# The second mixture of experts and the second selective scan in one stage, and one more tile of lag in the feed-forward stages

## The chip, the core and the metric

The kernel runs on one core of a Trainium2 chip. The metric is the device time of one execution in microseconds (us), the median of the runs. The engines are TensorE (PE; PEld is its weight load), VectorE (DVE), ScalarE (ACT), GpSimd (POOL) and SyncE (SP, which here only issues DMAs). Each engine takes its own instructions in order; they meet by semaphores, and an instruction waits for those that were put ahead of it.

## What is computed

A residual network of four layers over 1024 tokens (4 x 256) with 256 features; each layer adds a mixer and a feed-forward part, each on a layer norm of x. The diff touches three of the eight parts, those of layers 1 to 3:

```python
# layer 1, feed-forward: 32 experts, 32 null experts, top 8 of 64, at most 128 tokens an expert
scores = softmax(xn @ w_cls.T);  idx = top_k(scores + bias, 8);  w = scores[idx] / sum * 1.5
x = x + (1 + w_null.sum) * sum over experts e < 32 of  w_e * ((silu(g) * u) @ w_down[e]),   g, u = split(xn @ w_gate_up[e])
# layer 2, mixer: a selective scan driven by ctx (4 x 256 x 128); z is the layer norm of x and only gates the result
u = silu(causal_conv4(ctx @ in_proj.T) + b);  dt_lo, B, C = split(x_proj @ u);  d = softplus(dt_proj @ dt_lo + b)
state[n] = state[n] * exp(d * A[n]) + d * u * B[n]   (n < 16 states, along the 256 positions)
x = x + ((sum_n state[n] * C[n] + D * u) * silu(z)).T
# layers 2 and 3, feed-forward: 8-bit activations, ternary weights; layer 2 is gated, with a Hadamard transform ahead of each quantization
x = x + quant(had(silu(gate) * up)) @ w_down     # layer 2
x = x + quant(relu(up) ** 2) @ w_down            # layer 3
```

The scan's inputs come from ctx alone. The mixture's result enters the scan layer only through the gate silu(z) and the residual sum.

## The kernel before

The program runs eight stages one after another (`program`): ssm0, moe0, attn1, moe1, ssm2, ffn2, attn3, ffn3, and then the store. A stage takes its own SBUF tiles and semaphores and holds one instruction list for each engine; a new stage starts when all engines have left the last. x lies in SBUF (`c.X`, 8 tiles of 128 tokens), and all stages share the eight PSUM banks `c.bank`.

**moe1** (printed below). Layer norm, logits, top 8, and for each expert the place of each of its tokens. Then a loop over slots n, in which several experts are in work at once. For expert e: VectorE makes a one-hot matrix (`make_hot`), TensorE multiplies it with token fields (`find`), VectorE turns the result into row numbers (`locate`), GpSimd gathers 128 rows of the normed x from DRAM (`gather`), TensorE transposes them (`turn`), ScalarE copies (`copy_turned`), TensorE multiplies with the gate and up weights (`hide`), ScalarE applies Silu, VectorE multiplies (`gate`), TensorE multiplies with the down weights (`lower`), ScalarE weighs the rows (`weigh`), and GpSimd scatters them, adding, into a copy of x in DRAM (`scatter`). Each scatter waits until the one before it has landed, and `weigh(e)` waits until that of e-2 has. SP loads each expert's weights through four buffers. After the last scatter SP reads x back.

**ssm2** is a call of `ssm_stage`, which also makes ssm0 and stays as it is. Its prologue makes the layer norm (VectorE and GpSimd), u, B and C, d (`magnitudes`, `exponentials`, `add_one`, `logarithm`, `finish_delta`) and sz = silu(z). Then 32 steps, 16 states for each of two halves of 512 positions (two sequences), with 256 channels as two tiles in one instruction. Of a step n: TensorE spreads row n of B over the partitions (`spread_b`), ScalarE copies it out (`copy_b`) and writes the decays exp(d * A) into PSUM (`decays`, two instructions, two pairs of banks that alternate), GpSimd makes d * u * B (`inputs`), VectorE scans, TensorE spreads C (`spread_c`), VectorE weighs (`weigh`), TensorE adds the product into y's banks (`add_state`). VectorE's order is

```python
            for n in range(1, STEPS):
                scan(n)
                if n == STATES + 1:
                    gating(0)
                weigh(n - 1)
                ...
            weigh(STEPS - 1)
            gating(NH - 1)
```

and between steps it also makes the second half's B and C (`take_bc(1)`), `add_one(1)` and `finish_delta(1)`. At the end y * sz is transposed on TensorE and added to x.

**ffn2 and ffn3** are `bitnet_stage`, gated or not. Eight tiles of tokens go through `run_slots`: four slots written out, a hardware loop for tiles 4 to 7, and then the drain slots. Per tile: hidden products on TensorE, activation on ScalarE (`first`, `relu`), in ffn2 the gate on VectorE, a transpose, a product and butterflies (`stages` on GpSimd, the last one on VectorE), in ffn3 a square on GpSimd into one buffer (`act2`); then `integers` on VectorE: the largest magnitude, the scale, the scaled tile `ar` and the clipped integers `aq`; then a transpose, a copy, the down product and `add`.

Of the kernel before, what the change touches and what calls it, by code (L numbers as in the profile page):

```python
# [1019 lines left out]
def moe1_stage(nc, c):  # L1020
# [5 lines left out]
    with Stage(nc, "moe1") as s:  # L1026
        ln = Norm(s)
        EZ = E1 + Z1
        FIELDS = 6
        cls = s.sb("cls", [P, KD, EZ])  # L1030
# [18 lines left out]
        rest = s.sb("rest", [P, NT, E1])  # L1049
# [25 lines left out]
        hidden, silu_done, act_ready = s.sem("hidden"), s.sem("silu_done"), s.sem("act_ready")  # L1075
        lowered, y_ready, scattered = s.sem("lowered"), s.sem("y_ready"), s.sem("scattered")
        x_back = s.sem("x_back")
        block = s.block()
        FIND, TURN, HID = 0, 1, 2
        LAST = E1 - 1  # L1080

        @block.sync
        def _(sp):
            sp.dma_start(cls[:, :, :], c.d["cls1"]).then_inc(consts, 16)
# [22 lines left out]
            for h in range(NH):  # L1107
                sp.dma_start(c.X[:, 4 * h:4 * h + 4, :], sums[:, 4 * h:4 * h + 4, :]).then_inc(x_back, 16)
            sp.wait_ge(x_back, NH * 16)

        @block.tensor
        def _(pe):
            MM = nc.tensor.matmul
            ln.tensor_transposes(nc, pe, c)
            ln.wait_xt(pe)
            pe.wait_ge(consts, 6 * 16)
            for t in range(NT):
                for kt in range(KD):
                    ins = MM(c.bank[:, 4, t * EZ:(t + 1) * EZ], c.XNT[:, kt, t * P:(t + 1) * P],
                             cls[:, kt, :], start=(kt == 0), stop=(kt == KD - 1))  # L1120
            ins.then_inc(logits_in_psum, 1)


            pe.wait_ge(picked_ready, 1)
            for t in range(NT):
                for u in range(t + 1):
                    ins = MM(c.bank[:, 5, t * E1:(t + 1) * E1], (upper if u == t else c.onesb)[:, :],
                             pickedb[:, u, :], start=(u == 0), stop=(u == t))
            ins.then_inc(places_in_psum, 1)

            def find(e):

                if e == 0:
                    pe.wait_ge(fields_ready, 1)
                pe.wait_ge(hot_ready, e + 1)
                wait(pe, row_ready, e - 1)
                at = (e % 2) * 8
                for t in range(NT):
                    ins = MM(c.bank[:, FIND, at:at + FIELDS], hot[:, e % 2, t, :], fields[:, t, e, :], start=(t == 0), stop=(t == NT - 1))
                ins.then_inc(found_in_psum, 1)  # L1140

            def turn(e):

                pe.wait_ge(gathered[e % 4], 16 * (e // 4 + 1))
                wait(pe, xgT_ready, e)
                for kt in range(KD):
                    ins = nc.tensor.transpose(c.bank[:, TURN, kt * P:(kt + 1) * P], xg[:, e % 4, kt * P:(kt + 1) * P], c.ident[:, :])
                ins.then_inc(turned, 1)

            def hide(e):  # L1150
                pe.wait_ge(gu_in[e % 4], 16 * (e // 4 + 1))
                pe.wait_ge(xgT_ready, e + 1)
                wait(pe, act_ready, e - 1)
                for half in range(2):
                    for kt in range(KD):
                        ins = MM(c.bank[:, HID + e % 2, half * P:(half + 1) * P], gu[:, e % 4, kt, half * P:(half + 1) * P],
                                 xgT[:, kt * P:(kt + 1) * P], start=(kt == 0), stop=(kt == KD - 1))
                ins.then_inc(hidden, 1)

            def lower(e):  # L1160
                pe.wait_ge(down_in[e % 4], 16 * (e // 4 + 1))
                pe.wait_ge(act_ready, e + 1)
                wait(pe, y_ready, e - 1)
                MM(c.bank[:, HID + e % 2, DM:2 * DM], act[:, :], down[:, e % 4, :], start=True, stop=True).then_inc(lowered, 1)

            for n in range(E1 + 3):
                if 0 <= n - 2 <= LAST:
                    turn(n - 2)
                if 0 <= n - 3 <= LAST:
                    lower(n - 3)  # L1170
                if n <= LAST:
                    find(n)
                if 0 <= n - 2 <= LAST:
                    hide(n - 2)

        @block.scalar
        def _(a):
            ln.scalar(nc, a)
            ln.scalar_copies(nc, a, c)
            a.wait_ge(centred, 1)  # L1180
            nc.scalar.activation(scores[:, :, :], scores[:, :, :], ACT.Exp).then_inc(exps, 1)

            def copy_turned(e):
                a.wait_ge(turned, e + 1)
                wait(a, hidden, e)
                nc.scalar.copy(xgT[:, :], c.bank[:, TURN, 0:DM]).then_inc(xgT_ready, 1)

            def silu(e):
                a.wait_ge(hidden, e + 1)
                wait(a, act_ready, e)  # L1190
                nc.scalar.activation(gated[:, :], c.bank[:, HID + e % 2, 0:P], ACT.Silu).then_inc(silu_done, 1)

            def weigh(e):
# [3 lines left out]
                nc.scalar.activation(y[:, e % 2, :], c.bank[:, HID + e % 2, DM:2 * DM], ACT.Identity,  # L1197
                                     scale=found[:, e, 1:2]).then_inc(y_ready, 1)

            for n in range(E1 + 3):  # L1200
                if 0 <= n - 2 <= LAST:
                    copy_turned(n - 2)
                if 0 <= n - 3 <= LAST:
                    weigh(n - 3)
                if 0 <= n - 2 <= LAST:
                    silu(n - 2)

        @block.gpsimd
        def _(pool):
            nc.gpsimd.memset(blank[:, :], 0.0).then_inc(blank_set, 1)  # L1210
            pool.wait_ge(consts, 6 * 16)
            for k in range(3):
                ins = nc.gpsimd.tensor_copy(fields[:, :, :, k], token[:, :, k:k + 1].to_broadcast([P, NT, E1]))
            ins.then_inc(token_set, 1)

# [7 lines left out]

# [4 lines left out]

            pool.wait_ge(rows_out, 2 * 16)
            pool.wait_ge(sums_out, 2 * 16)  # L1230
            for n in range(E1 + 3):
                if n <= LAST:
                    gather(n)
                if 0 <= n - 3 <= LAST:
                    scatter(n - 3)

        @block.vector
        def _(v):
            chain = Count(v, v_chain)
            TT, TS = nc.vector.tensor_tensor, nc.vector.tensor_scalar  # L1240
            full = [P, NT, EZ]
            ln.vector(nc, v, chain, c)
            ln.vector_copies(nc, v, c)

            v.wait_ge(logits_in_psum, 1)
            logits = c.bank[:, 4, :].rearrange("p (t e) -> p t e", e=EZ)
            chain.done(nc.vector.tensor_reduce(peak[:, :], logits, AX, ALU.max))
            TT(scores[:, :, :], logits, peak[:, :].unsqueeze(2).to_broadcast(full), ALU.subtract).then_inc(centred, 1)
            v.wait_ge(exps, 1)
# [7 lines left out]
            for t in range(NT):  # L1257
                ins = nc.vector.max(top[:, t, :], biased[:, t, :])
            chain.done(ins)
            for t in range(NT):  # L1260
                ins = nc.vector.match_replace(left[:, t, :], top[:, t, :], biased[:, t, :], -3.0e38)
            chain.done(ins)
            chain.done(TT(picked[:, :, :], left[:, :, :], biased[:, :, :], ALU.not_equal))
            nc.vector.tensor_copy(pickedb[:, :, :], picked[:, :, 0:E1]).then_inc(picked_ready, 1)
# [994 lines left out]
```

## Time and profile before

| | |
|---|---|
| median of 3 runs | 1274.88 us (1272.13 to 1278.96) |
| profiled execution | 1272.56 us, span 1270.7 us |
| mean granted clock of TensorE | 0.847 of 2.4 GHz |
| busy shares of the span | PE 72%, PEld 53%, DVE 72%, ACT 46%, POOL 44% |

The span is the time from the first to the last instruction of the profiled execution. A row of stretches gives each engine's busy time in that stretch, the granted clock (0.50 is 1.2 GHz, 1.00 is 2.4 GHz) and the mean busy share of the 16 DMA engines. In a timeline a row is one instruction or a run of equal ones: start, duration, engine, line, what it writes and reads, and in brackets how long the engine had been idle and what ended that. A matmul row counts the passes that an f32 product is cut into.

### The profile page before, as it was taken

What the parts mean: (1) busy time and instruction counts of PE and PEld (TensorE: products, weight loads), DVE (VectorE), ACT (ScalarE), POOL (GpSimd) and SP (SyncE); (2) the same over time, 40 slices, a digit from 0 to 9 for tenths busy, and PEclk for the clock granted to TensorE, in tenths of its full rate; (3) what the DMA queues carried; (4) which work ended last, traced back from release to release, by engine and by line L of the source; (5) the groups of instructions that cost most, each with busy time, mean ns of one, the idle gap of its engine ahead of it and who ended that gap; (6) DMA issues with size and microseconds to landing.
All of it is one profiled execution on the core that took longest, in us unless ns stands there. A gap on an engine that the chain in (4) does not pass through costs nothing. (4 is left out here: it accounts for less than half of the span.)

```text
span 1270.7 us, 16678 instructions
## 1 busy us (share of the span) xinstructions
PE 919.9 (72%) x4954; PEld 669.8 (53%) x4954; DVE 918.2 (72%) x1611; ACT 589.2 (46%) x1185; POOL 556.3 (44%) x419
## 2 busy tenths in 40 slices
PE   6467667989969999999996276662656774774654
PEld 2122255877858998899885255551212223463422
DVE  6889977888666878888885744430799996576654
ACT  6454426232447778777872122221555532442332
POOL 0776613554445565456431155552065650453022
PEclk8788978999988999999996577666779897886866
DMA  3000051111010000000004066663000000000001
GB/s 86 1 1 0 1 215 37 41 33 41 17 42 26 26 25 12 25 25 19 19 1 131 25 149 139 143 126 70 4 1 0 1 0 9 1 0 5 1 0 34
DMA packets 38465, 48.60 MB, mean 38 GB/s; under 512 B 6464, under 2 KB 31056, under 8 KB 37680
## 3 DMA queue, kind: packets, MB, share of 16 engines
q1 hardware_dynamic: 32272, 39.62, 10.2%
q0 software_dynamic: 6144, 8.39, 4.1%
q8 instruction: 23, 0.38, 0.1%
q14 instruction: 26, 0.21, 0.1%
HBM read 40.40 MB, written 7.60 MB: 38 GB/s over the span
## 5 line engine op out<-in xcount | busy, mean ns | idle before, releaser
L562 POOL TENSOR_TENSOR ssm_dbu<-ssm_du,ssm_b_sb 128x1024 f32<-128x1024 f32 x62 | 147.9, 2387 | 121.5 <-DVE ssm_state L627 59.6
L627 DVE TENSOR_TENSOR_SCAN ssm_state<-bank,ssm_dbu 128x1024 f32<-128x1024 f32 x64 | 146.0, 2282 | 11.0 <-ACT bank L495 6.8
L395 PE MATMUL bank<-ssm_prod,ident 128*128 128x512 f32 x256 | 135.1, 655 | 0.0
L1625 POOL TENSOR_TENSOR attn_k<-attn_kg,attn_rk 128x512 fp32r<-128x512 f32 x32 | 41.3, 1291 | 128.0 <-ACT attn_rk L1535 112.0
L495 ACT ACTIVATE bank<-ssm_delta,ssm_a_neg 128x510 f32<-128x510 f32 x128 | 83.4, 687 | 14.7 <-DVE ssm_state L627 14.7
L505 ACT COPY ssm_b_sb<-bank 128x512 f32<-128x512 f32 x64 | 37.4, 585 | 96.7 <-PE bank L383 72.3
L254 PE MATMUL bank<-moe_xt,moe_w1s 128*128 128x512 f32 x288 | 76.1, 416 | 7.8 <-ACT moe_act L839 7.8
L388 PE MATMUL bank<-ssm_bc,sel 96*128 96x512 bf16 x64 | 26.7, 417 | 73.7 <-DVE ssm_prod L635 73.5
L1226 POOL DMA_INDIRECT sum_rows<-moe_y,moe_row x32 | 50.9, 1591 | 60.8 <-ACT moe_y L1197 52.8
L635 DVE TENSOR_TENSOR ssm_prod<-ssm_state,bank 128x1024 f32<-128x1024 f32 x64 | 76.4, 1194 | 1.0 <-PE bank L388 1.0
L395 PEld LDWEIGHTS bank<-ssm_prod,ident 128*128 128x128 f32 x256 | 54.2, 212 | 40.2 <-issue 36.4
L1555 ACT ACTIVATE attn_probs<-bank,attn_shift,attn_rq 128x256 f32<-128x256 f32 x128 | 71.4, 566 | 4.8 <-DVE attn_shift L1674 3.1
L866 ACT CAST moe_hid<-moe_scaled 128x512 fp32r<-128x512 f32 x48 | 28.4, 620 | 97.1 <-DVE moe_scaled L982 97.1
L254 PEld LDWEIGHTS bank<-moe_w2s,moe_hid 128*128 128x128 f32 x576 | 72.1, 192 | 1.9
L254 PE MATMUL bank<-moe_w2s,moe_hid 128*128 128x256 f32 x576 | 72.8, 283 | 0.0
L254 PEld LDWEIGHTS bank<-moe_xt,moe_w1s 128*128 128x128 f32 x288 | 55.4, 197 | 26.2 <-ACT moe_act L839 14.0
L254 PE MATMUL bank<-attn_wvo,attn_mixed 128*128 128x256 f32 x384 | 65.6, 307 | 4.7 <-DVE attn_mixed L1688 4.2
L388 PEld LDWEIGHTS bank<-ssm_bc,sel 96*128 96x128 bf16 x64 | 6.3, 98 | 116.8 <-DVE ssm_prod L635 116.1
L254 PEld LDWEIGHTS bank<-attn_wvo,attn_mixed 128*128 128x128 f32 x384 | 54.5, 190 | 16.0 <-DVE attn_mixed L1688 8.7
L254 PE MATMUL bank<-attn_k,attn_q 128*128 128x256 f32 x384 | 57.8, 288 | 1.3 <-POOL attn_k L1629 1.3
L1669 DVE TENSOR_REDUCE attn_peak<-bank 128x2 f32<-128x512 f32 x64 | 43.6, 681 | 19.7 <-PE bank L254 19.6
L1696 DVE SCALAR_TENSOR_TENSOR X<-bank,attn_inv,X 128x256 f32<-128x256 f32 x128 | 55.3, 473 | 2.9 <-PE bank L254 2.9
(319 smaller groups left out, 2443.6 us busy)
## 6 DMA issues: line engine op xcount, KB each, us to landing
moe_gu<-in_gu SPq DMA_DIRECT2D x32, 256.0 KB, 2.8
moe_w<-in_w SPq DMA_DIRECT2D x24, 256.0 KB, 2.6
attn_wqkv<-in_wqkv SPq DMA_DIRECT2D x16, 256.0 KB, 2.7
moe_down<-in_down SPq DMA_DIRECT2D x32, 128.0 KB, 2.8
moe_wraw<-in_up SPq DMA_DIRECT2D x2, 1024.0 KB, 12.4
moe_wraw<-in_down SPq DMA_DIRECT2D x2, 1024.0 KB, 14.2
attn_wo<-in_wo SPq DMA_DIRECT2D x16, 128.0 KB, 2.5
X<-in_x SPq DMA_DIRECT2D x2, 512.0 KB, 6.4
```

Source lines behind the costliest of these rows:

```text
L254: ins = nc.tensor.matmul(out, x(i), y(j), start=not into and first and n == 0, stop=into or (last and n == len(terms) - 1), skip_group_che ...
L395: ins = nc.tensor.matmul(c.bank[:, Y + et, :], c.ident[:, :], prod[:, n % 2, et, :], start=False, stop=True, skip_group_check=True)
L495: ins = nc.scalar.activation(two(c.bank[:, 2 * r + et, :])[:, :, 1:L], two(delta[:, et, columns(h)])[:, :, 1:L], ACT.Exp, scale=a_neg[:, e ...
L505: nc.scalar.copy(b_sb[:, n % 2, :], c.bank[:, B0, :]).then_inc(b_copied, 1)
L562: nc.gpsimd.tensor_tensor(dbu[:, r, :, :], du[:, :, columns(h)], b_sb[:, r, :].unsqueeze(1).to_broadcast([P, 2, HALF]), ALU.mult).then_inc ...
L627: nc.vector.tensor_tensor_scan(flat(state[:, n % 3, :, :]), flat(c.bank[:, 2 * r:2 * r + 2, :]), flat(dbu[:, r, :, :]), 0.0, ALU.mult, ALU ...
L635: nc.vector.tensor_tensor(prod[:, n % 2, :, :], state[:, n % 3, :, :], c.bank[:, C0, :].unsqueeze(1).to_broadcast([P, 2, HALF]), ALU.mult) ...
L1226: nc.gpsimd.indirect_dma_start(out=sum_rows, out_offset=bass.IndirectOffsetOnAxis(ap=row[:, e:e + 1], axis=0), in_=y[:, e % 2, :], in_offs ...
L1555: ins = nc.scalar.activation(probs[:, b % 2, t, :], c.bank[:, S0 + b % 2, t * L:(t + 1) * L], ACT.Exp, bias=shift[:, b % 2, t:t + 1], scal ...
L1625: TT(k[:, r, 0, half(h)], kg[:, half(h)], rk[:, half(h)], ALU.mult).then_inc(k_rounded, 1)
L1669: nc.vector.tensor_reduce(peak[:, b % 2, :], c.bank[:, S0 + b % 2, :].rearrange("p (t l) -> p t l", l=L), AX, ALU.max).then_inc(peaked, 1)
L1696: ins = nc.vector.scalar_tensor_tensor(x, c.bank[:, O0 + b % 2, t * DM:(t + 1) * DM], inv[:, b, t:t + 1], x, ALU.mult, ALU.add)
```

## The change

moe1 and ssm2 become one stage, `mixture_and_scan_stage`, and the two feed-forward stages get one more tile of lag.

- The prologues are interleaved on every engine: the taps of the scan, the layer norm for the mixture, the projections, the logits and the softmax. The scan's softplus is `exponentials` with the addition of one on ScalarE.
- In the loop a slot holds step n of the scan and the work of up to four experts, counted from e = n - 3. The decays have one pair of banks in place of two: `decays(n)` waits for scan(n-1). The state has two buffers in place of three. `find` and `hide` have one bank each; `turn` shares its bank with `spread_b`.
- Silu of the expert's gate becomes Tanh on ScalarE and one more VectorE instruction, (tanh(g/2) + 1) * g, with the factor 0.5 in the routing weights.
- The layer norm that gates the scan is made after the loop, when x has come back from DRAM: statistics and shift on VectorE, the root on GpSimd, Silu with scale and bias on ScalarE. The first half's y is kept in SBUF (`y_first`) until then.
- In `bitnet_stage` the scaled tile `ar` is made on ScalarE (`scale_up`), `integers` falls into `measure` and `clip`, `aq` has three buffers, `wide3` and `act2` two, LAG is 4 and 3 in place of 3 and 2, and `run_slots` writes all slots out.

In the cut diff the comments that name an engine or a value are added.

```diff
+            for n in range(1, SLOTS):          # tensor; STEPS = 32, AFTER = 3, LAST = 31, SLOTS = 38
+                e = n - AFTER
+                if is_expert(e - 3):
+                    lower(e - 3)
+                if is_expert(e - 2):
+                    turn(e - 2, min(n + 2, STEPS))
+                    hide(e - 2)
+                if n + 2 < STEPS:
+                    if n + 2 == STATES:
+                        pe.wait_ge(bc_ready, 2)
+                    spread_b(n + 2)
+                if n < STEPS:
+                    spread_c(n)
+                if n == STATES + 1:
+                    pe.wait_ge(y_kept, 1)
+                    start_y(1)
+                if n <= STEPS:
+                    add_state(n - 1)
+                if is_expert(e + 1):
+                    if e + 1 == 0:
+                        pe.wait_ge(fields_ready, 1)
+                    find(e + 1)
...
+            def decays(n):                     # scalar
+                h = n // STATES
+                wait(a, scanned, n)
+                a.wait_ge(delta_ready, h + 1)
...
+                if is_expert(e - 3):
+                    weigh_y(e - 3)
+                if is_expert(e - 2):
+                    copy_turned(e - 2)
+                if n + 1 < STEPS:
+                    decays(n + 1)
+                if is_expert(e - 2):
+                    tanh_of_half(e - 2)
+                if n + 2 < STEPS:
+                    copy_b(n + 2)
+                if n == STATES - 4:
+                    logarithm(1)
+                if n == STATES:
+                    a.wait_ge(summed, STATES)
+                    nc.scalar.copy(y_first[:, :, :], c.bank[:, Y:Y + 2, :]).then_inc(y_kept, 1)
...
+                if is_expert(e - 3):           # gpsimd
+                    scatter(e - 3)
+                if n + 1 < STEPS:
+                    inputs(n + 1)
+                if is_expert(e):
+                    gather(e)
...
+            def gate(e):                       # vector
+                v.wait_ge(hidden, e + 1)
+                v.wait_ge(tanh_done, e + 1)
+                STT(both[:, :], tanh[:, :], 1.0, c.bank[:, HID, 0:P], ALU.add, ALU.mult).then_inc(both_ready, 1)
+                v.wait_ge(both_ready, e + 1)
+                wait(v, lowered, e)
+                TT(act[:, :], both[:, :], c.bank[:, HID, P:2 * P], ALU.mult).then_inc(act_ready, 1)
...
+                if n < STEPS:
+                    scan(n)
+                if n <= STEPS:
+                    weigh(n - 1)
+                if e + 1 == -1:
+                    find_places()
+                if e + 1 == 0:
+                    fill_fields()
+                if is_expert(e):
+                    locate(e)
+                if is_expert(e + 1):
+                    make_hot(e + 1)
+                if is_expert(e - 2):
+                    gate(e - 2)
+                if n == 5:
+                    v.wait_ge(raw_ready, 1)
+                    take_bc(1, raw[:, :])
+                if n == 7:
+                    correct(1)
+                if n == STATES - 3:
+                    finish_delta(1)
...
+            statistics(0)
+            statistics(1)
+            shifts(0)
+            shifts(1)
+            gating(0)
+            gating(1)
+            for b in range(B):
+                add_turned(b)
...
-        LAG = 3 if gated else 2
+        LAG = 4 if gated else 3
+        READY = 2 if gated else 1
...
+            def scale_up(n):                   # scalar, last in its slot: scale_up(n - READY)
+                a.wait_ge(steps, 4 * n + 4)
+                wait(a, aq_ready, n - 1)
+                nc.scalar.activation(ar[:, n % 2, :], wide[3][:, n % 2, :] if gated else act2[:, n % 2, :], ACT.Identity, bias=magic[:, 0:1],
+                                     scale=small[:, n, 2:3]).then_inc(scaled_up, 1)
...
-                if has(LAG - 1):               # vector, after the gates of tile n
-                    integers(n - LAG + 1, (r + LAG - 1) % 2)
+                if has(READY + 1):
+                    clip(n - READY - 1)
+                if has(READY):
+                    measure(n - READY)
                 if has(LAG):
-                    add(n - LAG, (r + LAG) % 2)
+                    add(n - LAG)
```

## Rows read from the trace of the kernel before

**Rows 1.** Stretches: length, then busy time of each engine, clock, DMA share, GB/s.

```profile
680.10:711.00 30.90, 12.14 (x84) 11.08 (x84) 20.65 (x70) 4.57 (x6) 3.45 (x4) 0.50 0.43 135
707.20:717.20 10.00, 1.14 (x36) 1.03 (x36) 9.42 (x20) 0.00 (x0) 0.00 (x0) 0.50 0.01 2
717.20:869.00 151.80, 98.20 (x638) 80.10 (x638) 61.53 (x160) 34.30 (x96) 81.31 (x62) 0.69 0.57 126
869.00:887.10 18.10, 1.19 (x2) 0.50 (x2) 0.03 (x1) 0.47 (x1) 4.40 (x3) 0.50 0.38 80
887.10:924.20 37.10, 21.15 (x32) 6.86 (x32) 26.36 (x53) 22.24 (x30) 2.93 (x3) 0.73 0.04 8
889.70:897.80 8.10, 5.38 (x8) 2.08 (x8) 6.16 (x26) 4.85 (x7) 1.68 (x1) 0.79 0.09 16
924.20:1044.20 120.00, 78.80 (x185) 29.74 (x186) 116.08 (x74) 61.12 (x100) 75.05 (x32) 0.90 0.00 0
1044.20:1051.70 7.50, 5.44 (x25) 2.99 (x23) 4.89 (x7) 0.00 (x0) 0.00 (x0) 1.00 0.00 0
```

**Rows 2.** Waits in the expert loop: us in total, times, longest.

```profile
ACT moe_y L1197 <- DMA sum_rows<-moe_y,moe_row: 72.8, 28, 3.9
```

**Rows 3.** Timeline of GpSimd in the expert loop.

```profile
793.54 1.59 POOL L1226 DMA_INDIRECT sum_rows<-moe_y,moe_row  x1 [1.82 <-ACT moe_y L1197]
795.43 0.99 POOL L1219 DMA_INDIRECT moe_xg<-xn_rows,moe_row  x1 [0.30 <-issue]
798.06 1.59 POOL L1226 DMA_INDIRECT sum_rows<-moe_y,moe_row  x1 [1.64 <-ACT moe_y L1197]
```

**Rows 4.** Timeline of VectorE in the scan loop, two scans.

```profile
1003.97 2.28 DVE L627 TENSOR_TENSOR_SCAN ssm_state<-bank,ssm_dbu 128x1024 f32<-128x1024 f32 x1
...
1007.28 2.28 DVE L627 TENSOR_TENSOR_SCAN ssm_state<-bank,ssm_dbu 128x1024 f32<-128x1024 f32 x1
```

**Rows 5.** Groups by line, 924 to 1043: busy us, mean ns, idle before.

```profile
L562 POOL TENSOR_TENSOR ssm_dbu<-ssm_du,ssm_b_sb 128x1024 f32<-128x1024 f32 x31 | 73.9, 2385 | 64.1 <-DVE ssm_state L627 35.9 <-DVE ssm_du L666 27.9 <-ACT ssm_b_sb L505 0.3
...
L495 ACT ACTIVATE bank<-ssm_delta,ssm_a_neg 128x510 f32<-128x510 f32 x62 | 40.4, 688 | 6.8 <-DVE ssm_state L627 6.8
...
L474 ACT ACT_TABLE_LOAD x1 | 1.3, 1283 | 0.0
```

**Rows 6.** Timeline of GpSimd in ffn3, two squarings.

```profile
1238.97 1.89 POOL L2075 TENSOR_TENSOR ffn_act<-ffn_act 128x1024 f32<-128x1024 f32 x1 [3.72 <-DVE ffn_aq L2144]
1244.49 1.89 POOL L2075 TENSOR_TENSOR ffn_act<-ffn_act 128x1024 f32<-128x1024 f32 x1 [3.63 <-DVE ffn_aq L2144]
```

**Rows 7.** Timeline of VectorE in ffn2, first gate of two tiles.

```profile
1121.20 0.73 DVE L2122 SCALAR_TENSOR_TENSOR ffn_act<-bank,ffn_back_w,ffn_unit 128x512 f32<-128x512 f32 x1
...
1130.94 0.74 DVE L2122 SCALAR_TENSOR_TENSOR ffn_act<-bank,ffn_back_w,ffn_unit 128x512 f32<-128x512 f32 x1
```

**Rows 8.** Groups by line, 711 to 870.

```profile
L1279 DVE TENSOR_TENSOR moe_hot<-moe_iota,moe_place 128x1024 bf16<-128x1024 f32 x32 | 39.0, 1218 | 0.0
...
L1197 ACT ACTIVATE moe_y<-bank,moe_found 128x256 f32<-128x256 f32 x31 | 14.7, 473 | 73.5 <-DMA sum_rows<-moe_y,moe_row 68.9 <-PE bank L1164 4.6
```

**Rows 9.** Two lines over the span: shortest, median, longest in ns.

```profile
L562 POOL TENSOR_TENSOR ssm_dbu<-ssm_du,ssm_b_sb x62: 2338/2354/3307, 30.5 to 1036.2; 128x1024 f32<-128x1024 f32 x62
...
L985 DVE TENSOR_TENSOR moe_hid<-moe_scaled,moe_hid x48: 683/693/1251, 204.9 to 353.5; 128x512 fp32r<-128x512 f32 x48
```

**Rows 10.** Timeline of TensorE: the logits, and two lowering products.

```profile
691.82 7.06 PE L1119 MATMUL bank<-moe_cls,XNT 128*128 128x64 f32 x32 [0.72 <-issue]
...
794.31 1.06 PE L1164 MATMUL bank<-moe_down,moe_act 128*128 128x256 f32 x2
...
798.75 0.60 PE L1164 MATMUL bank<-moe_down,moe_act 128*128 128x256 f32 x2
```

**Rows 11.** Scaling in ffn2 and clipping in both: shortest, median, longest in ns.

```profile
L2143 DVE TENSOR_SCALAR ffn_ar<-ffn_wide,ffn_small x8: 752/1240/1731, 1098.9 to 1164.1; 128x1024 f32<-128x1024 f32 x8
...
L2144 DVE TENSOR_SCALAR ffn_aq<-ffn_ar x16: 693/694/1637, 1099.8 to 1260.3; 128x1024 bf16<-128x1024 f32 x16
```

More of the change, by code:

```diff
@@ L1162, in lower @@
                 pe.wait_ge(act_ready, e + 1)
[L1163 to L1174, printed above, removed]
+                MM(c.bank[:, HID, DM:2 * DM], act[:, :], down[:, e % 4, :], start=True, stop=True).then_inc(lowered, 1)
@@ new lines, in _ @@
+            ins.then_inc(logits_in_psum, 1)
+            pe.wait_ge(diag_ready, 2)
+            pe.wait_ge(relu_ready, 2)
+            start_y(0)
+            spread_b(1)
+            pe.wait_ge(raw_ready, 1)
+            pe.wait_ge(dlo_ready, 2)
+            spread_c(0)
+            spread_b(2)
+            pe.wait_ge(picked_ready, 1)
+            for t in range(NT):
+                for u in range(t + 1):
+                    ins = MM(c.bank[:, HID, t * E1:(t + 1) * E1], (upper if u == t else c.onesb)[:, :],
+                             pickedb[:, u, :], start=(u == 0), stop=(u == t))
@@ L1183, in copy_turned, with copy_b @@
+            def copy_b(n):
+                a.wait_ge(b_in_psum, n + 1)
+                if n >= 2:
+                    a.wait_ge(first_dbu, 1)
+                    wait(a, dbu_ready, n - 2)
+                nc.scalar.copy(b_sb[:, n % 2, :], c.bank[:, B0, :]).then_inc(b_copied, 1)
             def copy_turned(e):
@@ new lines, in _ @@
+            ln.vector_statistics(nc, v, chain, c)
+            v.wait_ge(w_in, 3 * 16)
+            for et in range(2):
+                other_taps(0, et)
+            ln.vector_tiles(nc, v, c)
+            other_taps(1, 0)
+            take_low(0)
+            other_taps(1, 1)
+            take_bc(0, c.bank[0:REPS * 32, B0, :])
+            take_low(1)
+            copy_turned_xn(0)
+            for et in range(2):
+                TS(diagD[:, et, :], c.ident[:, :], cols[:, 2, et:et + 1], None, ALU.mult).then_inc(diag_ready, 1)
@@ L1277, in make_hot @@
-            def make_hot(e):
-                wait(v, found_in_psum, e - 1)
-                TT(hot[:, e % 2, :, :], iota[:, :].unsqueeze(1).to_broadcast([P, NT, P]),
-                   place[:, :, e:e + 1].to_broadcast([P, NT, P]), ALU.is_equal).then_inc(hot_ready, 1)
-            make_hot(0)
-            chain.done(TT(weight[:, :, :], weight[:, :, :], total[:, :].unsqueeze(2).to_broadcast(full), ALU.mult))
-            chain.done(nc.vector.tensor_reduce(null[:, :], weight[:, :, E1:EZ], AX, ALU.add))
@@ L1306, in gate @@
-            def gate(e):
-                v.wait_ge(silu_done, e + 1)
-                wait(v, lowered, e)
-                TT(act[:, :], gated[:, :], c.bank[:, HID + e % 2, P:2 * P], ALU.mult).then_inc(act_ready, 1)
-            for n in range(E1 + 3):
-                if n <= LAST:
-                    locate(n)
-                if n + 1 <= LAST:
-                    make_hot(n + 1)
-                if 0 <= n - 2 <= LAST:
-                    gate(n - 2)
+            scan(0)
+            pick()
@@ new lines, in statistics @@
+            def statistics(h):
+                t = slice(4 * h, 4 * h + 4)
+                v.wait_ge(x_back[h], 16)
+                for k in range(4 * h, 4 * h + 4):
+                    ins = nc.vector.bn_stats(stats[:, k, :], c.X[:, k, :])
+                chain.done(ins)
+                for k in range(4 * h, 4 * h + 4):
+                    ins = nc.vector.bn_aggr(mv[:, k, :], stats[:, k, :])
+                chain.done(ins)
+                TS(var[:, t], mv[:, t, 1], LN_EPS, None, ALU.add).then_inc(var_ready, 1)
```

593 lines of the change are left out of this document (427 added, 166 removed).

## The prediction

> **What bounds the kernel now.** I read the stretches first, since one share of busy time over 1270.7 us would mix nine stages. The mixture (680.1 to 887.1) and the second scan (887.1 to 1051.7) take 371.6 us one after the other, and each leaves an engine to the other [rows 1]: in the expert loop VectorE is busy 61.5 of 151.8 us, in the scan loop 116.1 of 120.0.
>
> The expert loop's time comes from the waits: 28 of 32 experts wait on ScalarE for the accumulating scatter of an earlier expert [rows 2]. On GpSimd two scatters start 4.52 us apart, and of that the engine works 1.59 + 0.99 us [rows 3]; 151.8/32 gives 4.75 us an expert. It is a chain through DMA that no engine fills. The scan loop is VectorE's: a step every 3.31 us [rows 4], scan plus weighing, while GpSimd (2.39 us a step) and ScalarE (two decays of 0.69) wait for it [rows 5]. So one stage has a latency chain, the other a full engine: that is why putting one over the other can pay.
>
> The feed-forward stages are chains too. In the last one two squarings on GpSimd start 5.52 us apart for 1.89 us of work [rows 6]: the squared tile has one buffer, and the next squaring waits until VectorE has reduced, scaled and clipped the last. In the gated one a slot is 9.74 us [rows 7].
>
> **The change, part by part: the slot of the merged loop.** 38 slots (n from 0; 1 to 37 run in the loop), each a scan step and a stage of four experts. Full slots are 5 to 31: 27.
>
> VectorE's work in one: scan and weighing 3.31 [rows 4], one expert 61.5/32 = 1.92 [rows 1], and one product more (the gate is now two instructions on 128x128, the second after the first): an estimate of 0.35 from the 1.92 for five instructions of which one is 1.22 [rows 8]. D = 5.58 us.
>
> GpSimd: scatter 1.59, gather 0.99 with 0.30 ahead of each [rows 3], input product 2.35 [rows 9]: 5.53 us.
>
> TensorE: 98.2/32 us an expert at 0.69 of its clock and 78.8/32 a step at 0.90 [rows 1], so 2.12 + 2.22 = 4.3 us at full clock, 8.7 at half, 1.2 GHz.
>
> ScalarE: weighing 0.47, two decays 1.38, three short copies, under 3.5 us. The single decay bank makes decays(n+1) wait for scan(n); that is 1.4 us beside 3.3 us of VectorE's other work, so it costs nothing as long as the expert's work stands there; in slots 1 to 4, too.
>
> A chain crosses the queues. GpSimd's order is scatter, inputs(n+1), gather. The scatter waits for ScalarE's weighed result, that for the lowered product on TensorE, that for the gate at the end of VectorE's previous slot; and scan(n+1) waits for inputs(n+1), queued behind the scatter. From gate to scan: 0.60 [rows 10], 0.47 [rows 8], a lead of the indirect DMA of 0.3 to 0.7 (estimate: 0.30 is the gather's), 1.59, 2.35 and five hand-overs of about 0.06: A = 5.6 to 6.0. It reaches from the end of slot n-1 to the start of slot n+1, so where A is longer than D two slots take A + D: a period of 5.6 to 5.8.
>
> A second ring stays inside: the hidden products now have one bank and wait until the expert before is weighed. Gate, lowering 0.6, weighing 0.47, copy 0.4, hidden products 1.2 (the 2.12 of an expert less the rest), and Tanh, which stands behind decays(n+1) on ScalarE and so behind scan(n): ready 4.0 us into the slot, where VectorE reaches the gate at 5.0. It costs nothing while TensorE is at full clock; at 1.2 GHz it is ready at about 4.5, still in time. On SP six weight loads go ahead of the mixture's constants, under 3 us, and the logits need those some 25 us later: nothing.
>
> Then the shared port. The one-hot compare (two SBUF inputs, 1.22 us) arrives about 3.8 us into the slot, when the input product runs on GpSimd (3.5 to 5.8). No row shows these two together. Near rows: the input product is 2.35 in the median and 3.31 where it began beside a two-input VectorE product, and such a product on VectorE goes from 0.69 to 1.25 beside GpSimd's [rows 9]. So +0.95 on A or +0.56 on D: 6.1 to 6.4. Bounds of the period: 5.6 (no contact) and 7.7 (the compare waits for the rest of the input product, 2 us more on D). I take 6.4, nearest to the row of the same instruction.
>
> The Trainium skill has a rule against this slot: SBUF — State Buffer, "Who interferes with whom", says that a VectorE instruction with two SBUF inputs and a GpSimd instruction that reads SBUF exclude each other for the whole instruction. By it the slot would be 7.7 us and the total 1225. The trace agrees where VectorE began first and not fully where GpSimd did: there VectorE lost 0.56 [rows 9].
>
> The gate uses Tanh in place of Silu, between Exp instructions. No row shows Tanh; two table loads of 1.28 us [rows 5] per slot would be the upper bound, none the lower. ScalarE has 2.9 us of slack in a 6.4 us slot, but the chain gate to gate has under 1 us, so the bound is some +1.6 us a slot. I take none. The Trainium skill (ScalarE: Activation LUTs, "Table sets: the hidden batching unit") lists tanh in the set of exp, which gives none too.
>
> **The rest of the stage.** Prologue: VectorE's work is 20.65 + 26.36 [rows 1], less the second layer norm, which moves behind the loop (6.16), less the 3.5 of the placing that lie ahead of 711 and move to slot 1, plus the first scan (2.2, the 3.31 less the weighing): about 39. Ahead of the logits VectorE waits for TensorE: 7.06 us at a granted clock of 0.50, which is 1.2 GHz [rows 10], 5 of them uncovered, and for taps and projections about 4. 48 us (44 if the clock is high by then).
>
> Slots 1 to 4: 3.31 each, the placing and fields (9.4) [rows 1], two experts' locating and compares: 26.6. Work of the scan stage that stood between steps (120.0 - 32 x 3.31 = 14) stays but for the gating and an addition: 10.5. Six scatters are left after slot 31: 1.5, five times 4.75, then last landing and reload, 9.4 by the 18.1 of the loop's end [rows 1] less two scatters: 34.7. Then, exposed now, statistics, root, Silu, gating, transposes, addition: the 8.1 of the norm and the 7.5 of the old end [rows 1] overlap in halves; I take 11.5.
>
> Sum: 48 + 26.6 + 27 x 6.4 + 10.5 + 34.7 + 11.5 = 304.1, against 371.6: -67.5 us.
>
> **Feed-forward stages.** In the last one the squared tile is doubled and the scaling goes to ScalarE. VectorE's part of a tile is 5.52 - 1.89 = 3.63 us, less the scaling 0.75, plus the addition, some 0.5: 3.4, or 4.3 when the clip meets the squaring (0.69 against 1.64 [rows 11]); I take 4.0. Seven tiles x 1.5 = 10.5 saved; one hand-over more at the end is 0.4. In the gated one the scaling (0.75 to 1.73 [rows 11]) leaves VectorE, but ScalarE now scales tile n-2 after VectorE has measured it and before it copies and activates for the next gate: a ring of two 512-wide and three 1024-wide passes on ScalarE (0.69 and about 1.1, an estimate from 0.473 for 256 and 0.688 for 510 elements [rows 5, 8]), gate, clip and measurement (0.75 + 0.7 to 1.64 + 3.3): 9.1 to 10.1, so nearly the old 9.74. I count 0.3 a slot over five slots, and 2.4 at the drain, where transform(7) no longer queues behind integers that are late: -4. The unrolled loops cost nothing that a row shows. Both: -14.5, bounds -8 and -22.
>
> The sum goes against the profiled execution: 1272.56 us, 1.86 of it outside its span and 2.3 below the median of 1274.88. 1272.6 - 67.5 - 14.5 = 1190.6; I say 1190.
>
> **The rivals.**
> 1. Slots of about 5.7 us: no contact on the port. 27 x 0.7 = 19 less, and a better prologue: 1165. For it: the ring closes at 5.6 to 5.8. Against: the two instructions overlap in my schedule. 0.17.
> 2. Slots near 7.7 us: the port excludes, or Tanh loads tables, or the stages simply add (4.75 + 3.31 = 8.1). 27 x 1.3 to 1.7 = 35 to 46 more: 1225 to 1236. For it: the 3.31 row [rows 9]. 0.2.
> 3. TensorE at 1.2 GHz through the loop: 8.7 us a slot, +62, 1252. Against: it would then be always busy, and the scan loop, busy 66%, had 0.90 [rows 1]. 0.03.
> 4. Slower than before: the indirect DMAs on GpSimd stretch, since VectorE is now busy beside them, and the input product, and so the scan, queues behind them. It must take 82/27 = 3 us more a slot, 9.4 us, before the gain is gone. Rows give at most 1 us (gather and scatter 2.6 us together [rows 3]). At 4 us: 1298. 0.03.
> 5. The overlap isn't had at all: some queue's order makes slots as long as both loops, and the reload exposes more: about the time before. 0.02.
>
> **How the numbers follow.** The forecast has 0.55 and its own range is 1172 to 1208. The range given goes from rival 1's lower bounds (5.6 a slot, feed-forward -22) to rival 2: 1154 to 1238. A measurement tells 0.5% (6 us) from no change; faster holds the forecast and rivals 1 to 3: 0.95; slower 0.03; same 0.02.
>
> **What would show it.** After: one stage of about 304 us in place of two of 371.6; scans in the middle of it 6.4 us apart, the compare 1.2 to 1.8 us, input products 2.35 to 3.3; squarings 4.0 us apart; gated slots 9.4. VectorE should be the busiest engine in the loop, with GpSimd close. I am wrong if scans are over 7.5 us apart, if table loads stand between Tanh and Exp, or if the gap from the last scatter to the next stage is much over 21 us.

## The result, and the profile after

The changed kernel takes 1221.6 us (median; 1216.3 to 1224.4), the kernel before 1275.3: ratio 0.957 (95% interval 0.953 to 0.962), 54 us faster. The forecast was 1190, so two thirds of the gain were had. The profiled execution took 1223.4 us, its span 1221.4.

The merged stage by stretches (the view that answers to [rows 1]; columns as there): prologue to the second scan, slots 1 to 4, slots 5 to 31, what is left of the experts with the reload, the gating.

```profile
683.20:733.10 49.90, 31.31 (x80) 16.85 (x80) 38.55 (x86) 27.26 (x39) 9.59 (x8) 0.64 0.29 89
733.10:763.10 30.00, 16.32 (x75) 6.71 (x76) 29.28 (x36) 7.25 (x12) 9.71 (x5) 0.61 0.01 5
763.10:969.00 205.90, 145.54 (x708) 83.12 (x707) 198.87 (x227) 76.39 (x161) 152.77 (x80) 0.86 0.38 85
969.00:1002.70 33.70, 15.32 (x91) 10.96 (x89) 7.79 (x23) 6.88 (x17) 14.07 (x11) 0.74 0.40 82
1002.70:1015.20 12.50, 3.93 (x16) 3.14 (x16) 9.20 (x28) 4.04 (x8) 2.05 (x2) 0.50 0.06 21
```

332.0 us, where the two stages of before took 371.6. The third line looks like a VectorE bound, busy 198.9 of 205.9 us. One slot of it on the timeline shows what this busy time is (VectorE, GpSimd and ScalarE's weighing, from the end of one gate to the scan behind the next):

```profile
941.51 0.29 DVE L1582 TENSOR_TENSOR mix_act<-mix_both,bank 128x128 f32<-128x128 f32 x1
941.72 2.28 DVE L1549 TENSOR_TENSOR_SCAN mix_state<-bank,mix_dbu 128x1024 f32<-128x1024 f32 x1
942.65 0.47 ACT L1393 ACTIVATE mix_y<-bank,mix_found 128x256 f32<-128x256 f32 x1 [3.92 <-PE bank L1255]
943.40 1.59 POOL L1479 DMA_INDIRECT sum_rows<-mix_y,mix_row  x1 [1.25 <-ACT mix_y L1393]
943.92 1.19 DVE L1556 TENSOR_TENSOR mix_prod<-mix_state,bank 128x1024 f32<-128x1024 f32 x1
944.47 2.92 POOL L1467 TENSOR_TENSOR mix_dbu<-mix_du,mix_b_sb 128x1024 f32<-128x1024 f32 x1
945.03 0.16 DVE L1571 TENSOR_REDUCE mix_found<-bank 128x2 f32<-128x6 f32 x1
945.22 0.21 DVE L1572 TENSOR_SCALAR mix_spare<-mix_found,mix_own 128x1 f32<-128x1 f32 x1
945.47 1.94 DVE L1573 SCALAR_TENSOR_TENSOR mix_row<-mix_found,mix_spare 128x1 uint32<-128x1 f32 x1
947.33 1.21 DVE L1561 TENSOR_TENSOR mix_hot<-mix_iota,mix_place 128x1024 bf16<-128x1024 f32 x1
947.68 1.74 POOL L1473 DMA_INDIRECT mix_xg<-xn_rows,mix_row  x1 [0.30 <-DVE mix_row L1573]
948.47 0.28 DVE L1579 SCALAR_TENSOR_TENSOR mix_both<-mix_tanh,bank 128x128 f32<-128x128 f32 x1
948.78 0.29 DVE L1582 TENSOR_TENSOR mix_act<-mix_both,bank 128x128 f32<-128x128 f32 x1
948.98 2.28 DVE L1549 TENSOR_TENSOR_SCAN mix_state<-bank,mix_dbu 128x1024 f32<-128x1024 f32 x1
```

The slot is 7.26 us. `mix_row`, one element a partition, takes 1.94 us and ends at 947.41, when GpSimd's product ends (947.39). (The product's record begins before the scatter's ends, at 944.99; from there to its end are 2.4 us, the usual length of it.) In slot 31, which has no product to issue, the same instruction takes 0.16 and the slot, from scan to the next weighing, 5.48 us:

```profile
963.52 2.28 DVE L1549 TENSOR_TENSOR_SCAN mix_state<-bank,mix_dbu 128x1024 f32<-128x1024 f32 x1
...
967.27 0.16 DVE L1573 SCALAR_TENSOR_TENSOR mix_row<-mix_found,mix_spare 128x1 uint32<-128x1 f32 x1
...
969.00 1.21 DVE L1556 TENSOR_TENSOR mix_prod<-mix_state,bank 128x1024 f32<-128x1024 f32 x1
```

5.48 and a hold of 1.78, the time that `mix_row` stands without working, make the 7.26. A held instruction is counted as busy, so no wait shows it: in the loop VectorE's idle time before scans is 2.7 us in all.

The feed-forward stages are 115.8 and 64.1 us long, where they took 118.8 and 73.5. The answers to [rows 6] and [rows 7], two late squarings of the last stage and three gates of the gated one (the first of a tile):

```profile
1199.81 1.89 POOL L2483 TENSOR_TENSOR ffn_act<-ffn_act 128x1024 f32<-128x1024 f32 x1 [2.53 <-ACT ffn_act L2423]
1203.73 1.89 POOL L2483 TENSOR_TENSOR ffn_act<-ffn_act 128x1024 f32<-128x1024 f32 x1 [2.03 <-ACT ffn_act L2423]
```

```profile
1065.97 0.75 DVE L2527 SCALAR_TENSOR_TENSOR ffn_act<-bank,ffn_back_w,ffn_unit 128x512 f32<-128x512 f32 x1 [2.54 <-ACT ffn_unit L2416]
...
1075.14 0.75 DVE L2527 SCALAR_TENSOR_TENSOR ffn_act<-bank,ffn_back_w,ffn_unit 128x512 f32<-128x512 f32 x1 [2.54 <-ACT ffn_unit L2416]
...
1083.83 0.75 DVE L2527 SCALAR_TENSOR_TENSOR ffn_act<-bank,ffn_back_w,ffn_unit 128x512 f32<-128x512 f32 x1 [2.15 <-ACT ffn_unit L2416]
```

### The profile page after: what moved, and what is told of

Same layout as the page of the kernel before. It is cut to its first block and busy times, and to the rows that moved or that the text cites. A ratio compares the mean times of both kernels' runs of the same rounds, so it can differ in the third digit from the quotient of the medians.

```text
span 1221.4 us, 16561 instructions
## 1 busy us (share of the span) xinstructions
PE 915.2 (75%) x4944; PEld 662.2 (54%) x4954; DVE 948.2 (78%) x1620; ACT 605.6 (50%) x1206; POOL 573.4 (47%) x423
## 5 line engine op out<-in xcount | busy, mean ns | idle before, releaser
L1467 POOL TENSOR_TENSOR mix_dbu<-mix_du,mix_b_sb 128x1024 f32<-128x1024 f32 x31 | 87.2, 2813 | 44.9 <-ACT mix_b_sb L1377 41.8
L562 POOL TENSOR_TENSOR ssm_dbu<-ssm_du,ssm_b_sb 128x1024 f32<-128x1024 f32 x31 | 73.1, 2359 | 60.1 <-ACT ssm_b_sb L505 37.1
L627 DVE TENSOR_TENSOR_SCAN ssm_state<-bank,ssm_dbu 128x1024 f32<-128x1024 f32 x32 | 73.1, 2286 | 10.3 <-ACT bank L495 7.7
L1479 POOL DMA_INDIRECT sum_rows<-mix_y,mix_row x32 | 54.5, 1704 | 52.5 <-ACT mix_y L1393 38.4
L1224 PE MATMUL bank<-mix_prod,ident 128*128 128x512 f32 x128 | 75.8, 724 | 0.0
L1549 DVE TENSOR_TENSOR_SCAN mix_state<-bank,mix_dbu 128x1024 f32<-128x1024 f32 x32 | 73.1, 2283 | 2.8 <-POOL mix_dbu L1467 2.7
L395 PE MATMUL bank<-ssm_prod,ident 128*128 128x512 f32 x128 | 70.3, 679 | 0.0
L1368 ACT ACTIVATE bank<-mix_delta,mix_a_neg 128x510 f32<-128x510 f32 x64 | 41.6, 682 | 53.9 <-DVE mix_state L1549 53.8
L1473 POOL DMA_INDIRECT mix_xg<-xn_rows,mix_row x32 | 52.8, 1651 | 23.9 <-DVE mix_row L1573 22.7
L1248 PE MATMUL bank<-mix_xgT,mix_gu 128*128 128x128 f32 x256 | 42.9, 320 | 20.2 <-ACT mix_xgT L1382 20.2
## 6 DMA issues: line engine op xcount, KB each, us to landing
moe_wraw<-in_down SPq DMA_DIRECT2D x2, 1024.0 KB, 14.5
```

What stands on the lines that cost most here:

```text
L395: ins = nc.tensor.matmul(c.bank[:, Y + et, :], c.ident[:, :], prod[:, n % 2, et, :], start=False, stop=True, skip_group_check=True)
L562: nc.gpsimd.tensor_tensor(dbu[:, r, :, :], du[:, :, columns(h)], b_sb[:, r, :].unsqueeze(1).to_broadcast([P, 2, HALF]), ALU.mult).then_inc ...
L627: nc.vector.tensor_tensor_scan(flat(state[:, n % 3, :, :]), flat(c.bank[:, 2 * r:2 * r + 2, :]), flat(dbu[:, r, :, :]), 0.0, ALU.mult, ALU ...
L1224: ins = MM(c.bank[:, Y + et, :], c.ident[:, :], prod[:, n % 2, et, :], start=False, stop=True, skip_group_check=True)
L1248: ins = MM(c.bank[:, HID, half * P:(half + 1) * P], gu[:, e % 4, kt, half * P:(half + 1) * P], xgT[:, kt * P:(kt + 1) * P], start=(kt == 0 ...
L1467: nc.gpsimd.tensor_tensor(dbu[:, r, :, :], du[:, :, columns(h)], b_sb[:, r, :].unsqueeze(1).to_broadcast([P, 2, HALF]), ALU.mult).then_inc ...
```

## The experiments

The theory: a VectorE instruction with two SBUF inputs that arrives during GpSimd's input product is held to the product's end, whatever its own size. The slot is then a ring: gate, lowering, weighing, scatter, product, the held instruction, compare, gate. In the slot shown, one gate ends at 941.80, the weighing at 943.12, the scatter at 944.99, the product at 947.39, `mix_row` at 947.41, the compare at 948.54 and the next gate at 949.07: one turn is 7.27 us. The rivals: `mix_row` is slow by itself; VectorE's own work is the bound; TensorE's clock; a hold that doesn't ask for the kind of inputs.

The rival of the clock needs no further run. The slots that begin at 890.21 and 897.47 both take 7.26 us, at granted clocks of 1.00 and 0.76, so a low clock doesn't make the steady slot. Some slots are longer: behind those at 838.26, 859.78 and 912.00, with clocks of 0.50, 0.77 and 0.59, the lowering comes late and the next slot takes 8.71, 8.26 and 7.91. That the clock is the reason there isn't shown.

**The two parts apart.** One kernel with the merged stage and the feed-forward functions of before, one with the old stages and the new functions.

> The merged stage of the changed kernel with the feed-forward stages of the kernel before. By the two traces the feed-forward stages gained 3.0 + 9.4 us: total 1234 us. By the forecast's 14.5: 1236. Rival (the traces' split is blurred by the clock and the gain lies in the merged stage alone): 1222 to 1227.

> The kernel before with the feed-forward stages of the changed one and nothing else. By the two traces 1275 - 12.4 = 1263 us, ratio 0.990. Rival (the gain of the feed-forward stages is had only behind the merged stage): 1273 to 1277. Together with the run that keeps the old feed-forward stages it tells whether the two parts of the change add up: -12 and -41 to -54.

Measured: 1235.6 us with the old feed-forward stages, ratio 0.968 [0.965, 0.971], so 41 us for the merged stage; 1258.6 with the new ones alone, 0.985 [0.982, 0.988], so 18 us. The second lies 4 us below the 1263 expected (its four runs take 1257.1 to 1263.2). The sum, 59, is near the 54 of both. The feed-forward part is worth 14 to 18 us: the rivals fall, and what is missing from the forecast lies in the merged stage.

**One input for `mix_row`.**

```
-STT(row[:, e:e+1], found[:, e, 0:1], float(N), spare[:, e:e+1], ALU.add, ALU.add)
+TS(row[:, e:e+1], found[:, e, 0:1], float(N), spare[:, e:e+1], ALU.add, ALU.add)
```

> The last instruction of locate, mix_row, takes the second column as a scalar operand, so that it has one tensor input in place of two. Theory (a VectorE instruction with two SBUF inputs that arrives while GpSimd's input product runs is held to the product's end, whatever its size): mix_row falls from 1.94 to about 0.2 us, the one-hot compare behind it is held in its place and reads about 3.0 us in place of 1.21, and the slot stays at 7.0 to 7.3 us; total 1215 to 1223 us. Rival (mix_row itself is slow there, through its uint32 output or the gather that waits for it): the compare stays at 1.21, the slot falls to 5.5 to 5.8 us, total about 1175 to 1190.

Measured: 1220.6 us, ratio 0.956 [0.954, 0.959], no gain. Three lines of its timeline:

```profile
931.31 2.91 POOL L1467 TENSOR_TENSOR mix_dbu<-mix_du,mix_b_sb 128x1024 f32<-128x1024 f32 x1
...
932.31 0.21 DVE L1573 TENSOR_SCALAR mix_row<-mix_found,mix_spare 128x1 uint32<-128x1 f32 x1
932.44 2.88 DVE L1561 TENSOR_TENSOR mix_hot<-mix_iota,mix_place 128x1024 bf16<-128x1024 f32 x1
```

The hold passed to the next instruction with two SBUF inputs: the compare ends 1.1 us after the product (934.22), and the slot is 7.20 us. `mix_row` wasn't slow by itself.

**More work for VectorE.** Two reductions of 0.69 us ahead of `locate`.

```
 if is_expert(e):
+    for k in range(2):
+        nc.vector.tensor_reduce(pad[:, 2 * e + k, :], scores[:, :, :], AX, ALU.add)
     locate(e)
```

> The changed kernel with 1.4 us of extra VectorE work in each expert's slot: two reductions of 512 elements with one SBUF input (0.69 each), ahead of locate; nothing reads their result. Theory (the slot is a ring that closes through GpSimd's product, and VectorE stands held for 1.8 us of it): the extra work goes into the hold, mix_row reads about 0.5 in place of 1.94, the steady slot stays at 7.2 to 7.5 us, and only the first slots, which are not held, grow; total 1222 to 1235. Rival (VectorE is busy for all of the slot, so it is the bound): the slot is 8.7 us, 32 x 1.4 = 45 more, total about 1266.

Measured: 1228.4 us, 7 more and not 45. Late scans stand 7.26 to 7.32 us apart (one 7.70), nearly as without the extra work; it went into the hold:

```profile
932.92 2.91 POOL L1468 TENSOR_TENSOR mix_dbu<-mix_du,mix_b_sb 128x1024 f32<-128x1024 f32 x1
933.47 1.27 DVE L1665 TENSOR_REDUCE mix_pad<-mix_scores 128x8 f32<-128x512 f32 x2
...
935.10 0.76 DVE L1574 SCALAR_TENSOR_TENSOR mix_row<-mix_found,mix_spare 128x1 uint32<-128x1 f32 x1
```

`mix_row` again ends with the product (935.86 and 935.83), but came later. So the engine that is busy 97% of the loop isn't its bound.

**The product ahead of the scatter.**

```
+if n + 1 < STEPS:
+    inputs(n + 1)
 if is_expert(e - 3):
     scatter(e - 3)
-if n + 1 < STEPS:
-    inputs(n + 1)
```

> GpSimd issues the input product of the next step ahead of the scatter-add, not behind it. Theory (slot = ring gate, lowering, weighing, scatter, product, held VectorE instruction, compare, gate): the product runs in the first 2.4 us of the slot beside the scan, which has one SBUF input, mix_row is 0.16 us, the slot falls from 7.27 to between 5.5 (VectorE's own work) and 6.3 us (GpSimd's product 2.35, scatter 1.6, gather 1.74 and leads of 0.6); total 1178 to 1197 us. Rival (the slot is set by TensorE at its granted clock or by VectorE's own work): slot 7.0 or more, total 1213 to 1225. Second rival (the scatter, now later, becomes the thing that holds mix_row or the compare): mix_row 0.16 but the compare or the row over 2 us beside an indirect DMA, slot 6.5 to 7.3.

Measured: 1185.1 us, ratio 0.927 [0.920, 0.933], 36 below the changed kernel. A slot of 6.32 us in its timeline:

```profile
910.34 2.46 POOL L1479 DMA_INDIRECT sum_rows<-mix_y,mix_row  x1 [0.17 <-issue]
...
913.11 1.00 POOL L1473 DMA_INDIRECT mix_xg<-xn_rows,mix_row  x1 [0.30 <-issue]
...
914.13 2.37 POOL L1467 TENSOR_TENSOR mix_dbu<-mix_du,mix_b_sb 128x1024 f32<-128x1024 f32 x1
...
915.52 1.00 DVE L1573 SCALAR_TENSOR_TENSOR mix_row<-mix_found,mix_spare 128x1 uint32<-128x1 f32 x1
916.45 1.21 DVE L1561 TENSOR_TENSOR mix_hot<-mix_iota,mix_place 128x1024 bf16<-128x1024 f32 x1
916.67 2.46 POOL L1479 DMA_INDIRECT sum_rows<-mix_y,mix_row  x1 [0.17 <-issue]
```

GpSimd is now without a gap (0.17 + 2.46 + 0.30 + 1.00 + 2.37 = 6.30), at the upper end of what was expected, and for a reason the theory had not priced: the scatter, issued 0.22 us after the compare began, takes 2.46 in place of 1.59. The product slid late again, and `mix_row` still loses 0.84.

**No second SBUF input.** `mix_row` as above, and the row of token numbers copied once to a free part of a PSUM bank, from which the compare reads it; all queues in their old order, then with the product first as well.

```
-TT(hot[:, e % 2, :, :], iota[:, :].unsqueeze(1).to_broadcast([P, NT, P]),
+TT(hot[:, e % 2, :, :], c.bank[:, M, 2 * P:3 * P].unsqueeze(1).to_broadcast([P, NT, P]),
    place[:, :, e:e + 1].to_broadcast([P, NT, P]), ALU.is_equal)
```

> The order of every queue as in the changed kernel. mix_row with one tensor input, as before, and the one-hot compare reads the row of token numbers from PSUM (copied there once), so that neither has two SBUF inputs. Theory (both were held for their second SBUF input): product 2.35, compare 1.21 without a hold, gather about 1.0; the slot falls to the larger of VectorE's own 5.5 us and half of (ring gate to scan 5.6 + 5.5), so 5.5 to 5.8; total 1163 to 1182. Rival (VectorE is held by GpSimd's product whatever its inputs): slot 6.9 to 7.3, total 1210 to 1222. Second rival (GpSimd is the next bound through its indirect DMAs): about 6.3, total 1183 to 1192.

> Both edits: GpSimd issues the input product ahead of the scatter, and neither mix_row nor the compare has two SBUF inputs. Theory: scatter 1.6 in place of 2.46, product 2.35, gather 1.0, GpSimd about 5.5 us a slot and VectorE 5.5; slot 5.5 to 5.7, total 1160 to 1178, and no more than 5 us below the run without contact in the old order, since VectorE's own work is the bound of both. Rival (the scatter-adds, which must land one after another, are the next bound): slot 6 or more, total above 1182.

Measured: 1181.2 us, ratio 0.927 [0.924, 0.930], and 1182.4, 0.927 [0.924, 0.930]. Rows of the first:

```profile
906.34 2.92 POOL L1467 TENSOR_TENSOR mix_dbu<-mix_du,mix_b_sb 128x1024 f32<-128x1024 f32 x1
...
907.40 0.21 DVE L1573 TENSOR_SCALAR mix_row<-mix_found,mix_spare 128x1 uint32<-128x1 f32 x1
...
907.53 1.22 DVE L1561 TENSOR_TENSOR mix_hot<-bank,mix_place 128x1024 bf16<-128x1024 f32 x1
...
909.42 1.00 POOL L1473 DMA_INDIRECT mix_xg<-xn_rows,mix_row  x1 [0.16 <-issue]
...
910.87 1.60 POOL L1479 DMA_INDIRECT sum_rows<-mix_y,mix_row  x1 [0.44 <-ACT mix_y L1393]
```

The compare runs at its own 1.22 in the middle of the product, gather and scatter at 1.00 and 1.60, and the late slots are 5.6 to 5.9 us: the bound of the forecast without contact. The gain over the changed kernel is 40 us, from two lines and one copy. With the product first the late scans stand 5.53 us apart; the totals can't be told apart, and the 1182.4 lies 4 us above what was expected of it, though the slots of 6 us or more that its rival asked for aren't there. With the product first VectorE's own work (5.48) is nearly all of the slot. In the old order five scans between 800 and 930 us still wait for the product, 2.2 us in all. That VectorE's work is now the bound is read from these traces; no run tests it. TensorE is busy 94.5 of 120 us there (800 to 920, old order), at a granted clock of 0.99.

**The compare moved instead.** `mix_row` with one input, the next expert's compare right behind the scan.

```
 scan(n)
+make_hot(e + 1)
 weigh(n - 1)
 locate(e)
-make_hot(e + 1)
```

The conditions on e are left out here; the first compare stays behind `fill_fields`.

> mix_row with one tensor input, and VectorE makes the next expert's compare right behind the scan, ahead of the weighing; GpSimd's order as in the changed kernel. Theory (what matters is only that no two-input instruction arrives during the product): the compare runs beside the scatter, which is stretched by up to 0.9 us, product and row run freely; slot 5.6 to 6.5, total 1172 to 1195. Rival (the order of VectorE's work is of no weight, GpSimd's chain sets 7.27): slot 7.0 or more, total 1213 to 1223.

Measured: 1255.0 us, ratio 0.984 [0.980, 0.987], 33 above the changed kernel: the expectation failed.

```profile
942.95 1.60 POOL L1479 DMA_INDIRECT sum_rows<-mix_y,mix_row  x1 [0.30 <-issue]
943.79 4.24 DVE L1561 TENSOR_TENSOR mix_hot<-mix_iota,mix_place 128x1024 bf16<-128x1024 f32 x1
944.02 2.91 POOL L1467 TENSOR_TENSOR mix_dbu<-mix_du,mix_b_sb 128x1024 f32<-128x1024 f32 x1
...
952.35 1.20 DVE L1561 TENSOR_TENSOR mix_hot<-mix_iota,mix_place 128x1024 bf16<-128x1024 f32 x1
```

The compare arrived while the scatter was running, was held by it and then by the product behind it (3 us in all), and the weighing, the row and the gate stood behind the compare. Late slots are 8.6 to 9.1 us. The hold is only in every second slot, though. In the next one the compare takes 1.20 (952.35), and VectorE waits 1.12 us for Tanh and 1.83 for GpSimd's product instead: behind the held compare the weighing and TensorE's additions of it come late, and the lowering, which stands behind those additions, starts only at 953.28. So the 33 us are the price of the whole order, not of the hold alone. The theory of the hold stands; that the scatter would give way to the compare was wrong. In these runs it gives way only where the compare began first, as in the run with the product ahead of the scatter.

**One-input compares.** Eight instructions in place of one.

```
-TT(hot[:, e % 2, :, :], iota..., place..., ALU.is_equal)
+for t in range(NT):
+    TS(hot[:, e % 2, t, :], iota[:, :], place[:, t, e:e + 1], None, ALU.is_equal)
```

> The queues' order of the changed kernel, mix_row with one tensor input, and the one-hot compare as eight instructions of 128 elements, each with one SBUF tensor (the token numbers) and the place as a scalar per partition. It asks which instructions are held. If only a second SBUF tensor input makes VectorE wait for GpSimd's product: no hold, eight times about 0.2 in place of 1.21, slot 5.8 to 6.2 us, total 1186 to 1200. If one-input tensor-scalar instructions between SBUF tiles are held too, as the changed kernel's mix_total of 8 elements was (1.82 us, ending with the product of 737.36 to 739.70): the first of the eight is held to the product's end, slot 7.2 to 7.8 us, total 1217 to 1236.

Measured: 1230.2 us, ratio 0.965 [0.961, 0.968].

```profile
936.12 2.92 POOL L1467 TENSOR_TENSOR mix_dbu<-mix_du,mix_b_sb 128x1024 f32<-128x1024 f32 x1
...
936.98 3.53 DVE L1562 TENSOR_SCALAR mix_hot<-mix_iota,mix_place 128x128 bf16<-128x128 f32 x8
```

The eight take 3.53 us and end 1.5 us after the product's end (939.04); in slot 31, which has no product, they take 1.65 (975.23). So they are held, though with one SBUF tensor each, and most late slots are 7.57 us, as the second alternative had it. It isn't the number of inputs alone that decides. One-input tensor-scalar instructions of 8 and of 128 elements between SBUF tiles are held, those of one element (`mix_spare`, `mix_row`) aren't.

## Why the forecast came out as it did

Of the 33 us between the 1190.6 worked out and the 1223.4 profiled, by the terms of the sum:

- **Slots 5 to 31, forecast 172.8: the step that failed.** They take 205.9 less 13.9 of the scan's extra work, 192.0 or 7.1 each. VectorE's own 5.58 was right (5.48). The contact was foreseen and mis-sized, and in the wrong place: `mix_row` is the first instruction with two SBUF inputs behind the weighing, and it loses 1.78, not the compare 0.56. Which of the two is held hardly matters: with the compare in its place the slot is 7.20. Of the 44 us above 27 times 5.48, the holds on `mix_row` make 39.8 (20 of 27 slots, 2.0 us on the mean), and VectorE's waits for the product and Tanh 4.0. The bound of 7.7, by a compare held to the product's end, was the right mechanism. I chose the near row of a two-input product (0.69 to 1.25 [rows 9]) as if the contact had a price. It was the rest of the other instruction, and there GpSimd's instructions last 0.74 us without contact, so no hold could be longer. That the hold is such a rest is shown by the run with extra work, where it shrinks by what is put ahead of it. The near row, in the kernel before, shows it too:

```profile
325.94 0.73 POOL L892 TENSOR_TENSOR moe_w2s<-moe_w,moe_one 128x256 fp32r<-128x256 f32 x1 [1.31 <-PE bank L254]
325.97 1.24 DVE L985 TENSOR_TENSOR moe_hid<-moe_scaled,moe_hid 128x512 fp32r<-128x512 f32 x1 [0.16 <-ACT moe_hid L866]
```

VectorE came 0.03 us after GpSimd and ended 0.54 after it: it was held to GpSimd's end. The prediction took this 0.56 for a hold that is less than full; that reading was wrong. Its 6.4 doesn't follow from its own prices either: 0.95 more on A makes (A + D) / 2 from 6.1 to 6.3, 0.56 more on D makes 6.1, and only both at once reach 6.4.

- **Rival 2 thus came true in its first form** (the port excludes), for less than its full price: 1221.6 where it said 1225 to 1236. The Trainium skill's rule (SBUF — State Buffer, "Who interferes with whom": the one that starts first has the shared ports for its whole instruction, the other blocks) is what the runs show. The slot that the prediction worked out by it, 7.7, is 0.4 above the steady one: 5.58 and 2 are 7.6, and the hold is 1.78. I weighed the rule against one row and should have asked what in that row limited the hold.
- **Slots 1 to 4: 30.0, forecast 26.6.** The same hold, twice: `mix_total` and `mix_null`, tensor-scalars of 8 elements, take 1.82 and 2.09 us; a third of the same size, with no product beside it, takes 0.17.

```profile
737.36 2.34 POOL L1467 TENSOR_TENSOR mix_dbu<-mix_du,mix_b_sb 128x1024 f32<-128x1024 f32 x1 [5.34 <-ACT mix_b_sb L1377]
```

```profile
737.91 1.82 DVE L1598 TENSOR_SCALAR mix_total<-mix_total 128x8 f32<-128x8 f32 x1
...
740.00 0.17 DVE L1600 TENSOR_SCALAR mix_total<-mix_total 128x8 f32<-128x8 f32 x1
```

- **Extras 13.9, forecast 10.5**: two instructions are held again. The last addition of `take_bc` (770.91) takes 3.95, beside a scatter and the product behind it, where the same line took 0.68 in the kernel before; `correct` takes 3.80 for its first instruction where the second, of the same size, takes 1.22. Without these holds the extras are 8.0. **Prologue 49.9 for 48, tail 33.7 for 34.7, gating 12.5 for 11.5**: right.
- **The feed-forward stages: -12.4 in the traces, forecast -14.5.** The squarings come 3.8 us apart on the mean (eight from 1176.8 to 1203.7), forecast 4.0; the gates 8.9 for 9.4. Right in size, a little more in the slot and less in the ends. (The prediction's own parts, 10.5 less 0.4 and 3.9, make 14.0.)
- **Tanh loads no table**: all seven table loads of the merged stage stand at the lines that ask for one (the logarithms, Silu and the return to Exp), none at the Tanh or Exp of a slot. The single decay bank cost nothing either: VectorE waits for no decay in the loop.
- The first mixture and the attention ahead end 3.1 us later than in the profile before, which the sum could not hold.

Rival 1 (no contact, 1165) is what the run without a second SBUF input comes to: its late slots are 5.6 to 5.9, near its 5.7, and its total is 1181, 16 above it; that sum took the other terms as in the forecast, and an earlier prologue.

Left open: whether the instructions that remain held in the first slots could be freed in the same way; it wasn't tried.

## What to carry to other kernels

An instruction that takes many times its usual length on a busy engine is a wait that the busy share hides: look for the other engine's instruction that ends with it, and count the rest of that instruction, not a price of contact from another place. Before VectorE and GpSimd are laid over each other, list which VectorE instructions have two SBUF inputs or are tensor-scalar operations between SBUF tiles with more than one element a partition, and when each arrives. Taking one operand to PSUM, or issuing GpSimd's product earlier, was worth 36 to 40 us here; the one reordering on VectorE that was tried cost 33.

## What the runs showed of the hardware that was not expected

- For an instruction with two SBUF inputs the hold doesn't depend on its size: one element a partition waited 1.78 us.
- GpSimd's indirect DMA instructions take part in it: the gather is 1.74 us beside a compare with two SBUF inputs and 1.00 beside one that reads PSUM; the scatter 2.46 and 1.60.
- A held VectorE instruction doesn't get in between two GpSimd instructions that follow each other: the compare of 1.2 us stood for 4.24.
